# Cross-attention and expert FFN on one core: moving the maxima's DMA issue and the context split to other places in the unit

### Which function is being tuned?

```python
def attn(q, k, v, mask, ...):
    qh, kh, vh = heads(q @ wq.T + bq), heads(k @ wk.T + bk), heads(v @ wv.T + bv)
    scores = einsum('bhqd,bhkd->bhqk', qh, kh) / sqrt(32)
    scores = where(mask == 0, -1e9, scores)
    return merge(einsum('bhqk,bhkd->bhqd', softmax(scores), vh)) @ wo.T + bo

x = x + attn(layernorm(x), ctx, ctx, mask, ...)
x = x + ffn(layernorm(x), Wg, W1, W2, W3)    # top-k by expert, silu gate, scatter add
```

### What was edited?

Both rows of the maxima are now issued by SyncE, high row first, and both only after the low part is done; ScalarE issues no DMA any more. ScalarE splits context tiles 2 and 3 of the next batch in unit 2, right after the high part of the maxima and ahead of `normed(b + 1, 2)`, where it did so in unit 3 between exponentials; GpSimd's subtractions for them move with it, between its first and second sum of unit 2. On SyncE the load of the mask (unit 2) and the stores of the normalised tokens and of the first router scores (unit 6) now stand ahead of the maxima rows of their unit, where they stood behind.

```diff
             def stack_max(unit, u):
                 par, q0 = (u // 2) % 2, (u % 2) * QW
                 sp.wait_ge(mx_split, 2 * unit + 2)
-                sp.dma_start(qs[ROWS_MAX + 1:ROWS_MAX + 2, par, :, q0:q0 + QW].bitcast(F32), mx_lo.bitcast(F32)).then_inc(mx_rows, 16)
+                for row, src in ((0, mx_hi), (1, mx_lo)):
+                    sp.dma_start(qs[ROWS_MAX + row:ROWS_MAX + row + 1, par, :, q0:q0 + QW].bitcast(F32),
+                                 src.bitcast(F32)).then_inc(mx_rows, 16)
...
+                    if u == 2 and not last:
+                        load_keep(b + 1)
                     if u == 6:
                         if not last:
                             stack_row(b + 1, 0)
+                        if not first:
+                            store_xn(b - 1)
+                            store_router(b - 1, 0)
...
                     if not (last and u == UNITS - 1):
                         stack_max(unit + 1, (u + 1) % UNITS)
-                    if u == 2 and not last:
-                        load_keep(b + 1)
-                    if u == 6 and not first:
-                        store_xn(b - 1)
-                        store_router(b - 1, 0)
...
-            def stack_max_hi(unit, u):
-                par, q0 = (u // 2) % 2, (u % 2) * QW
-                act.wait_ge(mx_split, 2 * unit + 1)
-                act.dma_start(qs[ROWS_MAX:ROWS_MAX + 1, par, :, q0:q0 + QW].bitcast(F32), mx_hi.bitcast(F32)).then_inc(mx_rows, 16)
-
...
                     exponentials(unit, 1, 0)
-                    if u == 3 and not last:
-                        split_ctx(b + 1, 2, None)
                     exponentials(unit, 1, 1)
-                    if u == 3 and not last:
-                        split_ctx(b + 1, 3, None)
...
                     if not (last and u == UNITS - 1):
                         maxima_hi(unit + 1)
-                        stack_max_hi(unit + 1, (u + 1) % UNITS)
                     fill("a", "k")
-                    if u == 1 and not last:
+                    if u in (1, 2) and not last:
                         for t in range(2):
-                            split_ctx(b + 1, t, jobs_done(b, first, last, "k", 3))
+                            split_ctx(b + 1, 2 * (u - 1) + t, jobs_done(b, first, last, "k", 3))
...
                     if u == 3 and not last:
                         keep_from_mask(b + 1)
-                        ctx_rest(b + 1, 2)
-                        ctx_rest(b + 1, 3)
                     add_up(unit, 0)
...
-                    if u == 1 and not last:
-                        ctx_rest(b + 1, 0)
-                        ctx_rest(b + 1, 1)
+                    if u in (1, 2) and not last:
+                        ctx_rest(b + 1, 2 * u - 2)
+                        ctx_rest(b + 1, 2 * u - 1)
                     add_up(unit, 1)
```

More of the change, by code:

```diff
@@ L723, in _ @@
             maxima_hi(0)
-            stack_max_hi(0, 0)
             def body(b, first, last):
```

### What did one profiled run look like?

The page is one execution under the profiler, slowest core; times in us unless marked ns, Lnnn a source line. Parts: engine busy times, 40 slices in busy tenths (PEclk is TensorE's granted clock), DMA queues, the critical chain, the costliest instruction groups (busy, mean ns, idle before and its releaser), DMA issues. The chain is left out here.

```text
span 3107.1 us, 51340 instructions
## 1 busy us (share of the span) xinstructions
PE 2850.4 (92%) x17729; PEld 2177.1 (70%) x17729; DVE 1783.7 (57%) x2246; ACT 1289.2 (41%) x2200; POOL 1524.0 (49%) x994
## 2 busy tenths in 40 slices
PE   5999999999999999999999961499999999999998
PEld 3667777776776777677777640388888888788887
DVE  3666776676676667667667637635353434435331
ACT  2555555565555555555555431013222222322221
POOL 2677787787777778777777643111111121111110
PEclk8899999999999999999999985599999999999999
DMA  4455454545545554554555412113233232313221
GB/s 153 116 154 158 127 153 146 161 134 168 158 119 149 151 166 131 155 153 124 159 158 141 116 55 88 55 28 109 45 91 85 60 98 54 98 42 104 68 48 20
DMA packets 147340, 349.34 MB, mean 112 GB/s; under 512 B 16241, under 2 KB 17521, under 8 KB 140977
## 3 DMA queue, kind: packets, MB, share of 16 engines
q1 hardware_dynamic: 131760, 312.45, 34.3%
q0 software_dynamic: 14336, 33.56, 6.0%
q10 hardware_dynamic: 1024, 0.53, 0.1%
HBM read 227.33 MB, written 117.70 MB: 111 GB/s over the span
## 5 line engine op out<-in xcount | busy, mean ns | idle before, releaser
L847 DVE TENSOR_REDUCE mx<-ps_max 128x2 f32<-128x1024 f32 x512 | 626.5, 1224 | 415.3 <-PE ps_max L495 415.2
L669 ACT ACTIVATE probs<-ps_exp 128x512 f32<-128x512 f32 x1024 | 610.1, 597 | 459.9 <-PE ps_exp L506 450.5
L994 POOL TENSOR_TENSOR psumk<-psumk,probs 128x1024 f32<-128x1024 f32 x256 | 611.5, 2389 | 18.0 <-ACT probs L669 2.8
L1678 POOL DMA_INDIRECT out<-y,idx_out x64 | 102.8, 1606 | 920.9 <-DVE y L1574 730.5
L994 POOL TENSOR_TENSOR psumk<-probs 128x1024 f32<-128x1024 f32 x128 | 304.5, 2379 | 402.3 <-PE ps_av L534 373.7
L506 PEld LDWEIGHTS ps_exp<-qs,ks 100*128 100x128 f32 x2048 | 368.4, 190 | 148.6 <-issue 62.0
L506 PE MATMUL ps_exp<-qs,ks 100*128 100x256 f32 x2048 | 434.3, 295 | 30.5 <-DMA qs<-rows 28.1
L1432 PE MATMUL ps_h<-exT_hi,ew_hi 128*128 128x512 f32 x1024 | 402.1, 393 | 1.5 <-DVE exT_lo L1550 1.5
L1432 PE MATMUL ps_h<-exT_lo,ew_hi 128*128 128x512 f32 x1024 | 399.4, 390 | 0.0
L1432 PE MATMUL ps_h<-exT_hi,ew_lo 128*128 128x512 f32 x1024 | 399.1, 390 | 0.0
L495 PE MATMUL ps_max<-ks,qs 98*128 98x512 f32 x1024 | 339.0, 412 | 39.2 <-DVE mx L847 33.1
(11 more groups left out here) (203 smaller groups left out, 4885.7 us busy)
## 6 DMA issues: line engine op xcount, KB each, us to landing
qs<-q_parts SPq DMA_DIRECT2D x192, 256.0 KB, 4.7
ks<-k_parts SPq DMA_DIRECT2D x192, 256.0 KB, 6.7
w_stage<-in_weights SPq DMA_DIRECT2D x48, 1024.0 KB, 4.8
tok<-in_x SPq DMA_DIRECT2D x32, 1024.0 KB, 6.5
k_parts<-k_st SPq DMA_DIRECT2D x64, 512.0 KB, 2.9
q_parts<-q_st SPq DMA_DIRECT2D x64, 512.0 KB, 6.2
ctx_f<-in_ctx SPq DMA_DIRECT2D x64, 256.0 KB, 7.4
out<-tok SPq DMA_DIRECT2D x64, 256.0 KB, 6.1
```

Source lines behind the costliest of these rows:

```text
L669: nc.scalar.activation(probs[:, kt, h, :], ps_exp[:, h, :], ACT.Exp, scale=SCALE).then_inc(exp_done, 1)
L847: nc.vector.tensor_reduce(out=mx[:, :, pair], in_=ps_max[:, :, :], axis=AX_X, op=ALU.max).then_inc(max_done, 1)
L994: nc.gpsimd.tensor_tensor(out=psumk[:, :, :], in0=probs[:, 0] if step == 0 else psumk[:, :, :], in1=probs[:, step + 1], op=ALU.add).then_i ...
L1678: pool.indirect_dma_start(out=out, out_offset=bass.IndirectOffsetOnAxis(ap=idx_out[:, i:i + 1], axis=0), in_=y[:, i % HTT, :], in_offset=N ...
```

### How fast was the old version?

| what | value |
|---|---|
| time, median of 3 runs | 3108.87 us (3106.77 to 3111.54) |
| profiled execution, its own time | 3108.87 us |
| its span | 3107.1 us |
| PE / PEld / DVE / ACT / POOL busy | 92 / 70 / 57 / 41 / 49% of the span |
| attention, 76 to 1865 us | PE busy 1696.8 of 1789.0 us, granted clock 0.98, DMA share 0.50 |
| split of one context tile, `ctx_hi<-ctx_f` (ACT) | 0.622 us median, 64 of them |
| `ctx_lo<-ctx_f,ctx_hi` (POOL) | two in 2.55 us |
| ACTq issue of `qs<-rows` | 0.596 us median, 128 of them |
| SPq issue of `qs<-rows` | 0.606 us median, 128 of them |

### What was expected?

TensorE, busy 1697 of 1789 us in attention, was taken to set the pace. The terms 45 + 8 + 15 + 8 - 8 = +68 us led to a forecast of 3175 us, range 3125 to 3210.

### Did it help?

Slower: a run takes 1.7% more time than it did.

The changed kernel takes 3161.06 us (median, 3157.72 to 3165.25) beside 3110.18 us for the kernel before; the ratio is 1.0166, 95% interval 1.0148 to 1.0183. It is slower by 51 us.

A forecast was written before the change was run, and what follows sets the result against it.

The forecast's parts named there:

- The wait for the context: Unit 2: ScalarE waits for context tiles 2 and 3 before splitting; 3.0 us in each of 15 batches, +45 us.
- TensorE's transpose in unit 2: Unit 2: transpose of the tile normalised behind the splits starts near 1103.7, not 1099.27; next unit's scores 1106.3, not 1103.34.
- The wait for the rows is swallowed in that place: Between unit 2 and the next unit's first scores: the 1.16 us wait for maxima rows disappears in the context delay.
- Rows 0.6 us later, +23 us: Maxima rows: low one issued second, 0.6 us later; 14 existing waits grow (8 us), remaining hundred add 15 us.
- a hundred further places: Places where TensorE did not yet wait for rows: little slack, an estimated 0.15 us each, 15 us.
- The store ahead of the rows, 0.5 us per batch: Unit 6: a 1 MB store goes ahead of the maxima rows, some 0.5 us in 15 batches, 8 us.
- ScalarE's relief, -8 us: Attention: ScalarE is relieved of 128 issues of 0.6 us, shortening TensorE's waits for token tiles; 8 us taken off.
- The sum: Whole kernel: context wait, rows, store and ScalarE's relief together, 45 + 8 + 15 + 8 - 8 = +68 us.

### Why was the prediction right on the time, and where its steps missed?

The main cause of the 51 us is that ScalarE now asks for context tiles 2 and 3 before they have landed. In the batch shown they are issued 4.5 us before ScalarE reaches them, and over the kernel they land a median of 7.7 us after issue. ScalarE waits 58.2 us in 15 places, and all that stands behind in its order waits too, among it the last exponentials of unit 2, which the next scores of TensorE need. With this move alone, nothing else changed, the kernel took 3143.4 us (ratio 1.0111, 1.0083 to 1.0138), and with the full change but without these loads 3098.2 us, at the same place of the splits. So the landing costs, not the work.

It costs twice. Below, a stretch is the time from ScalarE's copy of the maxima in one unit to that in the next, as a mean over 14 of the 16 batches. In the stretch from unit 2 to unit 3 (17.74 us for 15.01, 38.2 us in 14 batches) TensorE idles 2.65 us instead of 1.27, 19.3 us in 14 batches. Its busy time for the same instructions is 15.08 us instead of 13.73, another 18.9 us, mostly because the granted clock falls to 1.2 GHz: for 51.2 us in 12 of the 14 batches, beside 6.8 us in 2 before. About 15 of the 18.9 us are the clock's, an estimate from the batches in which it did not fall, where TensorE was busy 13.78 us in the changed kernel and 13.50 in the one before. In the changed kernel the two batches in which it stayed at 2.4 GHz took 16.19 us, the nine with the shorter fall 17.70 and the three with the longer 18.87. The fall comes in or just behind a wait of TensorE of 2.4 us, where that wait was 1.1 us before; without the loads there is no fall in this stretch in any of the batches.

- **The wait for the context: near in size, but by luck, and wrong in its path.** Predicted was 3.0 us per batch, 45 us, all of it waiting of TensorE. Measured was 2.73 us per batch in that stretch, 38 us, and only 1.38 us of it is idle time; the other 1.35 us is slower work, most of it at the lower clock, for which the prediction had no term. The prediction led the wait through TensorE's transpose in unit 2, which it took to need the tile normalised behind the splits. That transpose is of tile 0 and ran on time: 2.10 us after ScalarE's copy of the maxima, beside 2.11 before. The path goes over the last exponentials of unit 2 to the first scores of the next unit. These start 7.26 us after the copy instead of 5.84, 1.4 us later and not 3.0. So two errors made up for each other: the delay on this path is half of what the other one would have had, and the slower work took as much again.
- **The wait for the rows is swallowed in that place: right.** In the kernel before TensorE waits there 15.7 us over 14 batches; in the changed one no such wait is left in that stretch. With the splits put back and the rest of the change kept it returned as 23.4 us. That is also why the costs don't add: taking the splits back gave 18 us, while moving them alone had cost 33. The kernel with the splits put back takes 16.31 us for the stretch from unit 2 to unit 3, and the one with only the rows moved to SyncE 15.03. The two differ in the mask load and the stores now ahead of the rows. The packets point to the mask load, for which the prediction had no term: the rows' last packet ends 5.64 us after ScalarE's copy of the maxima in the first, 4.92 us in the second, and 4.97 us in the kernel before with only the stores moved ahead. Of the 1.28 us between the two kernels 0.58 us is idle time of TensorE and 0.71 us slower work, with the clock down in 8 batches instead of 2. The mask load was not run alone, and the change as a whole hides it.
- **Rows 0.6 us later, +23 us: wrong.** With both rows issued by SyncE and nothing else changed the kernel took 3102.4 us, ratio 0.9986 (0.9976 to 0.9997), and TensorE waited for rows 29.7 us in 29 places, beside 28.1 in 29. The estimate that a hundred further places had little slack had no row behind it. The last packet of the rows did not even end later: 4.92 us after ScalarE's copy of the maxima in unit 2, beside 4.94. The Trainium skill (DMA: Bandwidth & Descriptors, Issuing engines are not separate DMA queues) says that transfers started by different engines run on the same DMA engines and that starting them on several only saves the issuers' time; the run agrees, and here the issuer whose time mattered was ScalarE.
- **The store ahead of the rows, 0.5 us per batch: mis-sized.** Alone it lengthened the stretch behind it by 1.17 us (15.63 for 14.46) and the kernel by 19 us, ratio 1.0054 (1.0037 to 1.0071). The store was issued 4 us ahead of the row, and the row was late all the same. The 0.5 us had no row behind it; the store landed a median of 8.5 us after its issue there. By the Trainium skill (DMA: Bandwidth & Descriptors, Queues, rings and completion order) each DMA engine takes the descriptors of one ring in order, and the low row and the store are both on SyncE's queue. The trace shows that this order is not the whole of it: the high row, which ScalarE issued on its own queue in that kernel, ended 4.24 us after the copy of the maxima, beside 1.84 us before. So the store held up rows on both queues.
- **ScalarE's relief, -8 us: right.** The stretch of unit 5 fell from 13.54 to 13.08 us in every kernel in which ScalarE issues no rows, 6.4 us in 14 batches, and TensorE's wait for token tiles fell from 10.8 to 4.9 us.

The sum came near (+68 predicted, +51 measured) in part by luck. The rows were charged 23 us that they didn't cost, the store 8 us where it cost 16 to 19, and the fall of the clock, which stands nowhere in the sum, made up for a delay of TensorE that was half of the predicted one.

Two things stay open. The first is why the clock falls as often as it does. With the stores put back and the rest of the change kept the kernel was 26 us faster; the stretch from unit 6 to unit 7 explains 16, and another 11 lie in the stretch from unit 2 to unit 3. There TensorE idles almost as long (2.58 us for 2.65) and its wait is as long (2.4 us), but its busy time is 14.34 us for 15.08, with 23.9 us at 1.2 GHz in 7 batches instead of 51.2 us in 12. This division is of one profiled execution of each; the mean clock of the others, 0.958 to 0.960 for 0.956 to 0.957, goes the same way. The second is that 5 us of the 51 come in one unit of one batch, told of below.

### What carries over to other kernels?

Before an instruction is moved forward in an in-order engine, compare its new time with the landing of its data, and then list what stands behind it: the price is the delay of the first of those that the bottleneck engine needs. Then look at the granted clock behind the longer wait: here the slower work around the wait cost about as much as the wait itself. Issue a small transfer that the bottleneck waits for ahead of large ones; a lead of 4 us for the large one was too little here, and another queue for the small one did not help. Costs that end at the same wait do not add, so undoing one part of a change gives back less than that part costs alone.

### What did the hardware show beyond that?

- The second of two rows of 4 KB issued one behind the other did not arrive later. With both rows issued by SyncE and nothing else changed, SyncE is done issuing 2.07 us after ScalarE's copy of the maxima in unit 2, where it was done after 1.44 us before. But the rows' last packet ends after 4.92 us, beside 4.94, and TensorE's scores start 5.86 us after the copy, beside 5.84 (in unit 0 4.88 and 4.82). In the kernel before, the row that ScalarE issues 0.45 us ahead of the other also ends only 0.05 us before it. What moved the landing was the traffic issued ahead and not the time of issue: without the loads of context tiles 2 and 3 the rows end after 3.72 us.
- A wait of TensorE of 2.4 us was followed, or already met, by a granted clock of 1.2 GHz in 12 of 14 batches of the changed kernel. Matmuls of 512 columns then started 0.43 us apart, beside 0.23 us at 2.4 GHz. The same wait left the clock alone in 7 of 14 batches when the stores were put back.
- Leaving out 0.5 MB of loads per batch made the kernel faster than the original: the wait for rows in the stretch from unit 2 to unit 3 fell from 15.7 to 2.3 us over 14 batches. What is queued in unit 2 costs the kernel before up to 1.4 us per batch.
- The first unit of batch 8, where the batch loop takes its second turn, took 14.63 us before and 19.61 in the changed kernel, beside 12.7 in other batches, and 14.5 to 16.1 in the six others. Engines stand there with no releaser that the profile names. Of the 5 us more in the changed kernel 2.4 us is busy time of TensorE, which works 6.8 us at 1.2 GHz there behind a wait of 3.35 us; why it waits longer was not tried.
